# Magnitude and phase of a spectrum made group by group out of PSUM

## What was changed

The copies to SBUF are gone: ScalarE squares both parts straight from PSUM, and VectorE reads sign, absolute value and half tangent's numerator from there, all per group instead of per piece. A PSUM pair becomes free when half tangent and absolute value of its group are made. GpSimd has no work left in stage b: ScalarE takes over the squares, VectorE the addition of 1e-8. The multiplication by -4 is dropped; the phase rows of the local weights are multiplied by -4 once at the start, and sine and cosine take it as their scale, with clamps divided by it. The arctangents remain per piece; the table load of stage c is now issued ahead of them.

```diff
-            def magnitude(p):
-                power(MG, MG, p, 0.5, "tiny", s_mag_squared, s_mag_ln, s_mag)
-            def absolute(p):
-                act.wait_ge(s_mag_squared, im * NP + p + 1)
-                act.activation(piece(TT, p), piece(IM, p), ACT.Abs).then_inc(s_im_abs, 1)
...
-            for g, (k0, n) in enumerate(B2):
+            for g in range(NB2):
                 act.wait_ge(s_dft_h_made, im * NB2 + g + 1)
-                act.activation(RE[:, k0 * H:(k0 + n) * H], bank(2 * (g % 4), n * H), ACT.Copy).then_inc(s_re_copied, 1)
-                if g == ENDS[0] - 1:
-                    re_square(0)
...
+                act.activation(group(TT, g), parts_of(g)[1], ACT.Square).then_inc(s_im_square, 1)
+                act.activation(group(MG, g), parts_of(g)[0], ACT.Square).then_inc(s_re_square, 1)
+                if g >= 1:
+                    inverse(g - 1)
+                power(MG, g, 0.5, s_mag_squared, s_mag_ln, s_mag)
+            inverse(NB2 - 1)
+            load_set(act, SET_SIGMOID)
             for p in range(NP):
-                act.wait_ge(s_half_tan, im * NP + p + 1)
+                act.wait_ge(s_half_tan, im * NB2 + ENDS[p])
                 act.activation(piece(RE, p), piece(RE, p), ACT.Arctan).then_inc(s_half_angle, 1)
...
+            def sign(g):
+                dve.wait_ge(s_im_square, im * NB2 + g + 1)
+                dve.tensor_scalar(group(IM, g), parts_of(g)[1], 0.0, 0.5, ALU.is_ge, ALU.subtract).then_inc(s_im_sign, 1)
+            def square_sum(g):
+                dve.wait_ge(s_re_square, im * NB2 + g + 1)
+                dve.tensor_tensor(group(MG, g), group(MG, g), group(TT, g), ALU.add).then_inc(s_mag_squared, 1)
+            def absolute(g):
+                dve.wait_ge(s_im_sign, im * NB2 + g + 1)
+                dve.wait_ge(s_mag_squared, im * NB2 + g + 1)
+                dve.scalar_tensor_tensor(out=group(TT, g), in0=parts_of(g)[1], scalar=2.0, in1=group(IM, g),
+                                         op0=ALU.mult, op1=ALU.mult).then_inc(s_im_abs, 1)
+            def denominator(g):
+                dve.wait_ge(s_im_abs, im * NB2 + g + 1)
+                dve.wait_ge(s_mag, im * NB2 + g + 1)
+                dve.tensor_tensor(group(TT, g), group(TT, g), group(MG, g), ALU.add).then_inc(s_phase_den, 1)
+            def magnitude(g):
+                dve.wait_ge(s_phase_den, im * NB2 + g + 1)
+                dve.tensor_scalar(group(MG, g), group(MG, g), vec_of("tiny_mag"), None, ALU.add).then_inc(s_mag_done, 1)
+            def half_tan(g):
+                dve.wait_ge(s_phase_den_inv, im * NB2 + g + 1)
+                dve.scalar_tensor_tensor(out=group(RE, g), in0=parts_of(g)[0], scalar=TINY, in1=group(TT, g),
+                                         op0=ALU.add, op1=ALU.mult).then_inc(s_half_tan, 1)
+            for g in range(NB2):
+                sign(g)
+                square_sum(g)
+                absolute(g)
+                if g >= 1:
+                    magnitude(g - 1)
+                    half_tan(g - 1)
+                denominator(g)
+            magnitude(NB2 - 1)
+            half_tan(NB2 - 1)
...
-        def b_pool(pool, im):
...
 in b_pe:
                 if g >= 4:
-                    pe.wait_ge(s_re_copied, im * NB2 + g - 3)
-                    pe.wait_ge(s_im_copied, im * NB2 + g - 3)
+                    pe.wait_ge(s_im_abs, im * NB2 + g - 3)
+                    pe.wait_ge(s_half_tan, im * NB2 + g - 3)
...
 in e_act, e_dve and ahead of the loop over images:
-                act.activation(sine_of(p), angle_of(p), ACT.Sin).then_inc(s_sin_made, 1)
+                act.activation(sine_of(p), angle_of(p), ACT.Sin, scale=PHASE).then_inc(s_sin_made, 1)
...
+            dve.tensor_scalar(LW[C:P, :], LW[C:P, :], PHASE, None, ALU.mult).then_inc(s_weights_made, 1)
```

More of the change, by code:

```diff
@@ L37 @@
 HALF_PI = 1.5707963267948966
+PHASE = -4.0
 TINY = 1e-30
@@ L47 @@
 VECS = ["g1", "b1", "f1b", "f2b", "g2", "b2", "n1g", "n1b", "n2g", "n2b", "ob", "gcb", "se2b",
-        "se1b", "gate_mul", "gate_add", "minus_b2", "eps", "half_pi", "three", "tiny_mag", "tiny", "minus4", "unit", "se2b3", "f2c"]
+        "se1b", "gate_mul", "gate_add", "minus_b2", "eps", "half_pi", "three", "tiny_mag", "tiny", "unit", "se2b3", "f2c"]
 NLOADED = VECS.index("eps")
@@ L212, in build @@
         s_mag_squared = sem("s_mag_squared")
-        s_re_copied = sem("s_re_copied")
-        s_im_copied = sem("s_im_copied")
         s_re_square = sem("s_re_square")
         s_im_square = sem("s_im_square")
-        s_im_square_last = sem("s_im_square_last")
         s_mag_ln = sem("s_mag_ln")
@@ L221, in build @@
         s_phase_den_ln = sem("s_phase_den_ln")
-        s_im_factor = sem("s_im_factor")
         s_phase_den = sem("s_phase_den")
@@ L579, in piece, with group, parts_of @@
             return a[:, PIECES[p][0] * H:(PIECES[p][0] + PIECES[p][1]) * H]
+        def group(a, g):
+            return a[:, B2[g][0] * H:(B2[g][0] + B2[g][1]) * H]
+        def parts_of(g):
+            return [bank(2 * (g % 4) + ri, B2[g][1] * H) for ri in range(2)]
         def b_pe(pe, im):
@@ L630, in absolute @@
-            def absolute(p):
-                act.wait_ge(s_mag_squared, im * NP + p + 1)
-                act.activation(piece(TT, p), piece(IM, p), ACT.Abs).then_inc(s_im_abs, 1)
[L634 to L638, removed]
-            for g, (k0, n) in enumerate(B2):
-                act.wait_ge(s_dft_h_made, im * NB2 + g + 1)
-                act.activation(RE[:, k0 * H:(k0 + n) * H], bank(2 * (g % 4), n * H), ACT.Copy).then_inc(s_re_copied, 1)
-                if g == ENDS[0] - 1:
-                    re_square(0)
[L644 to L659, removed]
+            def power(a, g, expo, ready, ln, done):
+                act.wait_ge(ready, im * NB2 + g + 1)
+                act.activation(group(a, g), group(a, g), ACT.Ln, bias=vec_of("tiny")).then_inc(ln, 1)
+                act.wait_ge(ln, im * NB2 + g + 1)
+                act.activation(group(a, g), group(a, g), ACT.Exp, scale=expo).then_inc(done, 1)
@@ new lines, in inverse @@
+            def inverse(g):
+                power(TT, g, -1.0, s_phase_den, s_phase_den_ln, s_phase_den_inv)
+            for g in range(NB2):
+                act.wait_ge(s_dft_h_made, im * NB2 + g + 1)
+                act.activation(group(TT, g), parts_of(g)[1], ACT.Square).then_inc(s_im_square, 1)
[3 more added lines that the diff above has]
+                power(MG, g, 0.5, s_mag_squared, s_mag_ln, s_mag)
@@ L665, in b_dve @@
             b1_evac(dve, im, 1, lambda o_, i_: dve.tensor_copy(o_, i_))
[L667 to L679, removed]
@@ L681, in half_tan @@
-            def half_tan(p):
-                dve.wait_ge(s_phase_den_inv, im * NP + p + 1)
-                dve.scalar_tensor_tensor(out=piece(RE, p), in0=piece(RE, p), scalar=TINY, in1=piece(TT, p),
-                                         op0=ALU.add, op1=ALU.mult).then_inc(s_half_tan, 1)
[L685 to L699, removed]
+            def sign(g):
[4 more added lines that the diff above has]
+                dve.tensor_tensor(group(MG, g), group(MG, g), group(TT, g), ALU.add).then_inc(s_mag_squared, 1)
@@ L706, in b_dve @@
                 dve.wait_ge(s_half_angle, im * NP + p + 1)
-                dve.wait_ge(s_im_factor, im * NP + p + 1)
+                dve.wait_ge(s_im_sign, im * NB2 + ENDS[p])
                 dve.scalar_tensor_tensor(out=piece(RE, p), in0=piece(RE, p), scalar=0.5 * HALF_PI, in1=piece(IM, p),
                                          op0=ALU.subtract, op1=ALU.mult).then_inc(s_phase_done, 1)
-        def b_pool(pool, im):
[L712 to L720, removed]
         mp = MP.rearrange("p (k y) -> p k y", y=MPW)
@@ L732, in b_sync @@
                     else:
-                        sp.wait_ge(s_mag_done, im * NP + p + 1)
+                        sp.wait_ge(s_mag_done, im * NB2 + ENDS[p])
                     v = lay3(src, H)
@@ L744, in c_pe @@
             pe.wait_ge(s_borders_zeroed, (im + 1) * 3)
+            pe.wait_ge(s_im_abs, (im + 1) * NB2)
+            pe.wait_ge(s_half_tan, (im + 1) * NB2)
             for g in range(NC1):
@@ L779, in c_act @@
         def c_act(act, im):
-            load_set(act, SET_SIGMOID)
             a_taps = lambda a, g: a[:, 0:(CUT[g + 1] - CUT[g]) * QY]
@@ L1041, in e_act @@
                 act.wait_ge(s_angle_abs, im * NCP + p + 1)
-                act.activation(angle_of(p), angle_of(p), ACT.Sin, bias=vec_of("half_pi"), scale=-1.0).then_inc(s_cos_made, 1)
+                act.activation(angle_of(p), angle_of(p), ACT.Sin, bias=vec_of("half_pi"), scale=PHASE).then_inc(s_cos_made, 1)
                 if p + 1 < NCP:
@@ L1053, in clamp @@
                     dve.wait_ge(s_filtered, (im + 1) * NF)
-                dve.tensor_scalar(angle_of(p), angle_of(p), PI, -PI, ALU.min, ALU.max).then_inc(s_angle_clamped, 1)
+                dve.tensor_scalar(angle_of(p), angle_of(p), -PI / PHASE, PI / PHASE, ALU.min, ALU.max).then_inc(s_angle_clamped, 1)
```

(13 more changed lines are left out.)

## The computation

```python
    fft_feat = jnp.fft.rfft2(xn.astype(jnp.float32), norm='ortho')
    mag = jnp.abs(fft_feat) + 1e-08
    phase = jnp.arctan2(fft_feat.imag, fft_feat.real)
    fgn_in = jnp.concatenate([mag, phase], axis=1)
    local = hardswish(dwconv3(conv1x1(fgn_in, fgn_l1_w), fgn_dw_w))
    ...
    fm = dyn_filter(mag, mag_f)
    fp = dyn_filter(phase, phase_f)
    filtered = fm * jnp.cos(fp) + 1j * (fm * jnp.sin(fp))
```

## The kernel as it stood

| what | before |
|---|---|
| time, median of 3 runs | 29530.07 us |
| profiled execution: own time, span | 29529.95 us, 29528.2 us |
| granted TensorE clock, mean | 0.904 |
| busy: TensorE matmul, VectorE, ScalarE, GpSimd | 79%, 69%, 61%, 51% of the span |
| chain that ended last: PE, DVE, issue, ACT, POOL | 43%, 26%, 14%, 9%, 2% |

### Its profile

One profiled execution on the slowest core, in us unless ns is written; L12 is line 12 of the kernel. 1 busy time (PEld: TensorE's weight loads), 2 busy tenths in 40 slices (PEclk: granted clock), 3 DMA queues, 4 the chain that ended last, 5 costly groups with the idle time before them and its releaser, 6 DMA issues.

```text
span 29528.2 us, 402161 instructions
## 1 busy us (share of the span) xinstructions
PE 23462.2 (79%) x127364; PEld 17419.2 (59%) x127364; DVE 20250.6 (69%) x20972; ACT 18013.5 (61%) x26304; POOL 15035.0 (51%) x6866
## 2 busy tenths in 40 slices
PE   7787777877778777787777877778777787777877
PEld 5565655656556565565655656556565565655656
DVE  7666676666766767667676666766667666676666
ACT  6566665666656666566665666656666566665666
POOL 5445554455544555445554455544555445554455
PEclk9898988989889898898988989889888899888998
DMA  0111101111011110111101111011110111101111
GB/s 19 34 23 33 22 22 33 23 33 22 22 33 23 33 22 22 33 23 33 24 20 33 23 33 25 19 33 25 32 26 18 33 25 32 28 18 32 25 32 28
DMA packets 993843, 795.78 MB, mean 27 GB/s; under 512 B 78642, under 2 KB 869330, under 8 KB 992564
## 3 DMA queue, kind: packets, MB, share of 16 engines
q1 hardware_dynamic: 992628, 780.08, 12.1%
HBM read 138.57 MB, written 134.22 MB: 9 GB/s over the span
## 4 chain that ended last, share of the span: by engine, by line
PE 43%; DVE 26%; issue 14%; ACT 9%; SPq 3%; POOL 2%; DMA 2%; DVEq 1%; ACTq 0%; POOLq 0%
DVE parts L931 9%; PE ps L902 7%; PE ps L920 6%; PE ps L1103 5%; DVE ps L491 3%; DVE arena L541 3%; PE ps L335 2%; PE ps L1127 2%; PE ps L1016 2%; PE ps L1018 2%; PE ps L1106 2%; PE ps L1027 2%; PE ps L1110 2%; PE ps L366 2%; SPq L1313 1%
## 5 line engine op out<-in xcount | busy, mean ns | idle before, releaser
L979 POOL TENSOR_TENSOR arena<-arena 128x1152 f32<-128x1152 f32 x2080 | 6799.5, 3274 | 736.3 <-ACT arena L967 664.4
L555 POOL TENSOR_TENSOR arena<-arena 128x1024 f32<-128x1024 f32 x2048 | 3973.0, 1973 | 5570.6 <-DVE arena L524 3861.8
L967 ACT ACTIVATE arena<-ps 128x1152 f32<-128x1152 f32 x2080 | 4801.0, 2308 | 1084.1 <-PE ps L920 1084.1
L1280 POOL TENSOR_TENSOR parts<-arena,vectors 64x520 fp32r<-64x520 f32 x2048 | 2884.2, 1408 | 4395.2 <-ACT parts L1164 4287.0
L931 DVE TENSOR_REDUCE parts<-ps 128x128 fp32r<-128x1152 f32 x2080 | 2824.2, 1358 | 1060.1 <-PE ps L902 1056.0
L938 DVE TENSOR_REDUCE arena<-arena 128x128 f32<-128x1152 f32 x2080 | 2813.7, 1353 | 311.4 <-ACT arena L967 277.6
L1103 PE MATMUL ps<-parts,w_conv 128*128 128x512 f32 x9216 | 2622.4, 430 | 268.0 <-DVE parts L1224 268.0
L902 PE MATMUL ps<-parts 128*128 128x128 f32 x18720 | 2500.1, 281 | 297.4 <-ACT parts L952 297.4
L902 PEld LDWEIGHTS ps<-parts 128*128 128x128 f32 x18720 | 2499.6, 201 | 373.1 <-ACT parts L952 300.2
L911 PE MATMUL ps<-tables,arena 128*128 128x128 f32 x18720 | 2478.8, 278 | 119.4 <-POOL arena L979 119.4
L1103 PEld LDWEIGHTS ps<-parts,w_conv 128*128 128x128 f32 x9216 | 1762.6, 195 | 1210.9 <-DVE parts L1224 573.0
(11 more groups left out here) (175 smaller groups left out, 48173.7 us busy)
## 6 DMA issues: line engine op xcount, KB each, us to landing
arena<-arena SPq DMA_DIRECT2D x2048, 128.0 KB, 2.5
x_chan<-x_dram SPq DMA_DIRECT2D x512, 256.0 KB, 3.9
out_dram<-arena SPq DMA_DIRECT2D x1024, 128.0 KB, 2.6
arena<-arena SPq DMA_DIRECT2D x384, 152.0 KB
arena<-arena SPq DMA_DIRECT2D x128, 384.0 KB, 7.0
arena<-arena SPq DMA_DIRECT2D x384, 108.0 KB, 2.7
arena<-arena SPq DMA_DIRECT2D x64, 512.0 KB, 5.1
arena<-arena SPq DMA_DIRECT2D x64, 480.0 KB, 7.1
```

Of the source, the lines that this page charges most:

```text
L555: pool.tensor_tensor(pv[:, r], pb[:, r].unsqueeze(4).broadcast_to(shape), v[:, r].unsqueeze(2).broadcast_to(shape), ALU.mult).then_inc(s_p ...
L967: act.activation(EE[q % 2].rearrange("p (n b t) -> p b t n", b=3, t=3), logits(q), ACT.Exp).then_inc(s_filt_exp, 1)
L979: pool.tensor_tensor(d, e, win, ALU.mult).then_inc(s_filt_products, 1)
L1280: pool.tensor_tensor(lay3(XW2[mu % 2], XPW)[part_], x_rows, vec_of("unit")[part_].unsqueeze(2).broadcast_to([C, 4, XPW]), ALU.mult).then_i ...
```

## A guess before measuring

No engine was busy throughout; the cross-engine chain after TensorE's groups was taken to bound the stage. Running it beside TensorE saves 14 us an image, taken as 13.5: 32 x 13.5 = 432 us, giving 29100 us, range 28950 to 29270.

## Timing with the edit

Change in run time: -1.8%.

The changed kernel takes 28984.33 us, the median of 4 runs (28983.42 to 28985.22), against 29530.13 us before: the ratio is 0.9815, 95% interval 0.9803 to 0.9827. That is 545.8 us less, or 545.8 / 32 = 17.06 us per image.

What follows compares the result with a forecast made beforehand.

Steps and rivals of the forecast that it cites:

- the tail: Stage b's magnitude-to-signed-phase chain before stage c, from 4963.87 to 5022.51 us, all on the path once per image.
- The strongest way to a slower time: In stage b, handovers don't overlap: 7.8 us a group, stage ends 16 us later, about 30040 us; slower had 0.04.
- The price of a group: In stage b, 3.9 us each on ScalarE and VectorE per 512 columns, overlapping at about 4.0 us with handovers.
- The deduction for handovers not priced: Stage b's saving of 14 us an image, taken as 13.5 us.
- The last piece: End of stage b: table load, first arctangent and three products take 1.3 + 1.9 + 5.2 = 8.4 us against 10.0.
- The -4 and the idle GpSimd add nothing: In stage b, dropping the multiplication by -4 and leaving GpSimd without work were claimed to save no time.
- the 1.6 us that it counted on: From table load to products' end, 8.4 us against 10.0 before, where VectorE was still at the half tangents.

## Looking back

### Why the prediction was right, and where its size was off

**The main cause.** The change saves 545.8 us because magnitude and phase are now made group by group while TensorE makes the next groups, and because ScalarE and VectorE, freed of the copies, keep TensorE's pace: 3.58 and 3.59 us a group, with TensorE at 3.57. Of the 17.06 us saved per image, the kernel before with no GpSimd work in the stage, but pieces and copies kept, saved 4.2 us (29396.87 us). With groups and copies and no GpSimd, the copies placed one group ahead, it saved 10.3 us (29203.04 us), at 4.59 us a group set by ScalarE. Without the copies, in the changed kernel, it is 17.06 us. So in that order the -4 folded and GpSimd's absence gave 4.2, the grouping 6.1, and the missing copies, together with the absolute value that moved from ScalarE to VectorE, 6.8 us; the last two belong together, since the grouping is worth its full length only at TensorE's pace. Pieces that read PSUM without copies were not run.

**Direction and mechanism: right.** The prediction said that the tail, back and forth between engines, lies on the path once per image, and that the two engines would overlap when inverse and half tangent lag one group. Both are in the trace. The strongest way to a slower time, handovers that do not overlap at 7.8 us a group, did not happen. The changed kernel with the copies put back came part of the way: with VectorE's copy of a group queued behind the denominator of the group before, ScalarE waited 0.94 us in every round, a round took 5.65 us, and the time was 29495.67 us.

**The price of a group: too high.** This is the term that was mis-sized. The prediction took 4.0 us a group; it was 3.59, or 8 x 0.41 = 3.3 us an image. It added up recorded lengths, 3.9 us on each engine, and the trace has them so (VectorE's six operations 3.89 us, ScalarE's 3.88 us), but operations that wait for nothing start 0.08 to 0.1 us before the record of the one ahead ends. The first arctangent therefore came 15.9 us earlier on average, not 12.5. The deduction for handovers not priced, from 14 to 13.5 us, went the wrong way. With the 0.5 us of the products below, 13.5 + 3.3 + 0.5 + 0.5 = 17.8 us, close to the 17.96 us by which the stage ends earlier.

**The last piece: about right.** From the table load to the end of the products it forecast 8.4 us instead of 10.0; it took 4921.73 - 4913.80 = 7.9 us, since the products took 4.70 instead of 5.22 us. With the factor folded alone, and so no multiplication by GpSimd beside them, they took 4.70 us too.

**"The -4 and the idle GpSimd add nothing": wrong for the kernel before, right for the change.** Folding the factor alone took 103.5 us off, 3.2 us an image, since GpSimd's multiplications had held up VectorE's half tangents and products: the half tangents of the second and third piece took 6.09 us with them and 3.54 us without, and the products 5.22 and 4.70 us. The prediction looked for GpSimd's operations on the path and not for what they do to VectorE's; the 1.6 us that it counted on, because VectorE was still at the half tangents before, were such a delay. In the changed kernel GpSimd's additions and multiplications, put back per group, left the time as it was (28985.65 us). In part that was luck: the first arctangent came 2.14 us an image later, and as much came back behind it. The parts do not add up: what GpSimd costs depends on where VectorE's operands lie and on who sets the pace.

**Given back.** The stage ends 17.96 us earlier on average and 17.06 us arrive. 0.5 us are lost up to the filter stage, 0.34 of them behind stage c's first matmul. There TensorE starts at a granted clock of 0.50, the lower level of 1.2 GHz, after at least 12 us without a matmul. The mean of the next 10 us, averaged over the 32 images, was 0.746, against 0.785 before and 0.837 in the kernel with GpSimd put back, which entered the stage 2 us later and took as long in all. The stretch up to the filter stage follows this: 51.84, 51.50 and 50.86 us. As an estimate, 10 us at 0.837 instead of 0.746 are 0.9 us more of work at the full clock; 0.98 us was measured. So a shift of a microsecond or two here need not be worth its length: 2.1 us later cost nothing with GpSimd put back, and 2.6 us earlier brought 3.2 us with the factor folded alone. Why the clock rose sooner in one kernel than in another, and what takes the other 0.4 us, was not settled.

### What to carry to other kernels

Where a chain over several engines follows a producer, cut it to the producer's grain and let each engine's second half lag one group; then price a round as the larger of the engines' sums from start to start, not of recorded lengths, and look whether it meets the producer's pace. Copies out of PSUM that only feed elementwise work cost the engine that sets the pace (here, with ScalarE's absolute value, 6.8 us an image), and where such a copy stands in its queue can cost as much again (9.1 us). Before calling an off-path engine free, look at the same operation with that engine idle and busy.

### What the runs showed of the hardware

VectorE and GpSimd did not share time but took turns, and only for some operations. A sum of two SBUF operands over 2048 columns took 2.29 us alone and 4.79 us beside a GpSimd operation; over 512 columns 0.68 and 1.15 us. Operations of the same length with one operand in PSUM took 0.68 to 0.69 us with GpSimd idle and busy. GpSimd pays too: its multiplication of 2048 columns took 5.12 us beside VectorE's two-operand work in SBUF, while its square of the same size, made while VectorE only copied from PSUM, took 3.60 us. The Trainium skill, "SBUF — State Buffer", section "Who interferes with whom", states this rule: an instruction of VectorE with two SBUF inputs and a GpSimd instruction that reads SBUF exclude each other, and one with at most one SBUF input, outside the two-port modes, does not contend. The trace agrees, with the 1.15 and the 0.69 us above.

Reading PSUM instead of an SBUF copy cost VectorE nothing where a second operand came from SBUF: half tangent and absolute value over 512 columns took 0.68 to 0.69 us from PSUM, and the half tangent 0.69 us from SBUF. The sign, with one operand, took 0.69 us from PSUM and 0.42 us from SBUF. ScalarE's squares took 0.59 to 0.60 us from PSUM and 0.61 to 0.63 us from SBUF.
